# Projections of a paged-attention layer: order of the turned heads and of the next tile's input, five buffers for turned heads

## The edit

Turned heads get five buffers (`NO`) and five semaphores in place of two. On ScalarE `heads_high` moves from behind the squares of block n to ahead of the wait for block n. On VectorE `heads_low` moves from behind `rotate` of block n to ahead of it. The eight scaling steps of the next input run two to a block ahead of `rotate` (blocks 0 to 3) in place of one to a block behind it (blocks 0 to 7). `x_high` moves from the end of block 8 to the start of block 5, `x_low` from the end of block 9 to the start of block 6, `turn_x` from behind block 10 to behind block 9, and `keep_xt` stays at block 10.

```diff
-        NB, NR = 4, 4
+        NB, NR, NO = 4, 4, 5
-        turned = [sb(f"turned{i}", [P, 2 * D], F16) for i in range(2)]
+        turned = [sb(f"turned{i}", [P, 2 * D], F16) for i in range(NO)]
-        out_q = [sem(f"stored{i}") for i in range(2)]
+        out_q = [sem(f"stored{i}") for i in range(NO)]
+        XHIGH = 5
...
         def count(t, n):
-            return t * (ROT // 2) + n // 2
+            return t * (ROT // NO) + n // NO
...
     (tensor)
-                    if n == ROT and not is_tile(t, NT - 1):
+                    if n == ROT - 1 and not is_tile(t, NT - 1):
                         turn_x(t + 1, 1 - p)
...
     (scalar, heads_high)
-                after(act, out_q[n % 2], count(t, n) * 16)
+                after(act, out_q[n % NO], count(t, n) * 16)
...
     (scalar, body)
+                    if heads_at(t, n - 1):
+                        heads_high(*heads_at(t, n - 1))
+                    if n == XHIGH and not is_tile(t, NT - 1):
+                        x_high(t + 1, 1 - p)
                     act.wait_ge(blk_done, t * BLK + n + 1)
                     if n < ROT:
                         if n == 0:
                             after(act, root_in, t)
                         squares(t, n)
-                    if heads_at(t, n - 1):
-                        heads_high(*heads_at(t, n - 1))
...
-                    if n == ROT - 2 and not is_tile(t, NT - 1):
-                        x_high(t + 1, 1 - p)
...
     (vector, body)
-                    if n < ROT:
-                        rotate(t, p, n)
                     if heads_at(t, n - 1):
                         heads_low(*heads_at(t, n - 1))
-                    if n % 2 == 1:
-                        chunk_low(t, n // 2)
                     if not is_tile(t, NT - 1):
-                        if n <= XSTEPS:
-                            scale_step(t + 1, 1 - p, n)
-                        if n == ROT - 1:
+                        for step in range(2 * n, min(2 * n + 2, XSTEPS + 1)):
+                            scale_step(t + 1, 1 - p, step)
+                        if n == XHIGH + 1:
                             x_low(t + 1, 1 - p)
                         if n == ROT:
                             keep_xt(t + 1, 1 - p)
+                    if n < ROT:
+                        rotate(t, p, n)
+                    if n % 2 == 1:
+                        chunk_low(t, n // 2)
```

More of the change, by code:

```diff
@@ L755, in head_views @@
                 src = tq[n % 2][:, :].rearrange("p (h b s) -> p b h s", h=HB, b=BT)
-                dst = turned[n % 2][:, :].rearrange("p (b two h s) -> p b two h s", b=BT, two=2, h=HB)
+                dst = turned[n % NO][:, :].rearrange("p (b two h s) -> p b two h s", b=BT, two=2, h=HB)
                 return src, dst[:, :, 0], dst[:, :, 1]
             src = tq[n % 2][:, :].rearrange("p (h b s) -> p b h s", h=HB, b=BT)
-            dst = turned[n % 2][:, :].rearrange("p (b h two s) -> p b h two s", b=BT, two=2, h=HB)
+            dst = turned[n % NO][:, :].rearrange("p (b h two s) -> p b h two s", b=BT, two=2, h=HB)
             return src, dst[:, :, :, 0], dst[:, :, :, 1]
@@ L830, in store_heads @@
                 sp.wait_ge(low, idx + 1)
-                src = turned[n % 2][:, :]
+                src = turned[n % NO][:, :]
                 if n < QB:
@@ L838, in store_heads @@
                     src = src.rearrange("p (b c) -> p b c", b=BT)
-                sp.dma_start(dst, src).then_inc(out_q[n % 2], 16)
+                sp.dma_start(dst, src).then_inc(out_q[n % NO], 16)
             def store_values(t):
@@ L903, in _ @@
                 sp.wait_ge(c_out[i], 16 * NT * CHUNKS // 3)
-            for i in range(2):
-                sp.wait_ge(out_q[i], 16 * ((NT - 1) * ROT // 2))
+            for i in range(NO):
+                sp.wait_ge(out_q[i], 16 * ((NT - 1) * ROT // NO))
             sp.wait_ge(v_out, 16 * (NT - 1) * 4)
@@ L913, in _ @@
             store_values(NT - 1)
-            for i in range(2):
-                sp.wait_ge(out_q[i], 16 * (NT * ROT // 2))
+            for i in range(NO):
+                sp.wait_ge(out_q[i], 16 * (NT * ROT // NO))
             sp.wait_ge(v_out, 16 * NT * 4)
```

## The program it belongs to

```python
q = jnp.einsum('bsd,ed->bse', x, Wq).reshape(bsz, seqlen, HQ, D)    # 32 heads of 128
k = jnp.einsum('bsd,ed->bse', x, Wk).reshape(bsz, seqlen, HK, D)    # 8 heads
v = jnp.einsum('bsd,ed->bse', x, Wv).reshape(bsz, seqlen, HK, D)
q = _rmsnorm(q, q_norm_w); k = _rmsnorm(k, k_norm_w)                 # mean of squares over each head
q = _rope(q, pos); k = _rope(k, pos)                                 # rotation by tables of cos and sin
...                                                                  # keys and values from pages, softmax, output
```

## The kernel as it stood

| | |
|---|---|
| median of 3 runs | 2382.95 us (2371.11 to 2383.89) |
| profiled execution, its time | 2379.47 us |
| profiled execution, its span | 2377.8 us |
| TensorE busy | 2124.6 us (89%) |
| VectorE busy | 1706.7 us (72%) |
| ScalarE busy | 1489.5 us (63%) |
| GpSimd busy | 1072.9 us (45%) |
| the first and the last turn of a tile's input | at 225.9 and 856.9 us of the span |

### Profiler output for the unedited kernel

How to read it: one execution, slowest core, us unless ns; L and a number is a source line. 1 busy time by engine, 2 the same in 40 slices (tenths; PEclk the granted TensorE clock), 3 DMA queues, 4 the chain that set the end, 5 groups by cost and what they waited for, 6 DMA issues and landing times.

```text
span 2377.8 us, 62324 instructions
## 1 busy us (share of the span) xinstructions
PE 2124.6 (89%) x17328; PEld 1356.7 (57%) x17328; DVE 1706.7 (72%) x4445; ACT 1489.5 (63%) x4201; POOL 1072.9 (45%) x1841
## 2 busy tenths in 40 slices
PE   0886989989899995799998999998998999998999
PEld 0443444444444443567776776766776776776775
DVE  7786676767767674677776776776776776776774
ACT  0443666666666664667776776765775776776774
POOL 3342444444444443455444544544444544544542
PEclk9998999999999997999999999999998999999999
DMA  7884454555545448988887887876887887887882
GB/s 277 315 290 171 138 190 143 166 174 164 194 150 178 161 160 281 313 250 248 250 246 223 250 243 229 248 236 210 247 248 212 247 246 219 246 247 213 250 251 70
DMA packets 402162, 522.83 MB, mean 220 GB/s; under 512 B 50865, under 2 KB 297521, under 8 KB 399794
## 3 DMA queue, kind: packets, MB, share of 16 engines
q1 hardware_dynamic: 361010, 371.71, 50.2%
q0 software_dynamic: 40832, 147.34, 19.0%
HBM read 426.36 MB, written 92.54 MB: 218 GB/s over the span
## 4 chain that ended last, share of the span: by engine, by line
PE 52%; issue 4%; SPq 2%; DVE 2%; DMA 1%; POOL 0%; ACT 0%; DVEq 0%; POOLq 0%
PE att_y L1515 13%; PE att_scores L1469 13%; PE att_tr L1478 9%; PE att_o L1503 4%; PE att_o L1504 4%; PE att_o L1505 4%; SPq L95 1%; PE att_tr_new L1484 1%; PE att_o L1506 1%; PE att_scores L1470 1%; SPq L101 1%; DVE att_prob L1614 1%; DVE att_res L1643 0%; DMA att_values<-v_parts,att_idx 0%; DVE att_tpl L1638 0%
## 5 line engine op out<-in xcount | busy, mean ns | idle before, releaser
L1614 DVE CUSTOM_DVE_ANT_0 att_prob<-att_scores,att_mask 128x544 f32<-128x544 f32 x512 | 370.8, 724 | 337.0 <-PE att_scores L1470 263.8
L1546 ACT ACTIVATE att_tph<-att_tr 128x512 f16<-128x512 f32 x512 | 306.5, 599 | 374.7 <-PE att_tr L1478 372.9
L1415 POOL CAST att_parts<-wh 128x96 f16<-128x96 f32 x512 | 136.2, 266 | 623.4 <-DVE wh L1631 420.4
L1515 PE MATMUL att_y<-att_wo,att_ot 128*128 128x512 f16 x1536 | 409.7, 381 | 7.6 <-DVE att_res L1643 7.6
L1638 DVE TENSOR_TENSOR att_tpl<-att_tr,att_tph 128x512 f16<-128x512 f32 x512 | 349.6, 683 | 0.7 <-ACT att_tph L1546 0.5
L1478 PE MATMUL att_tr<-ident,wh 128*128 128x128 f32 x2048 | 331.9, 286 | 0.0
L1087 POOL TENSOR_TENSOR proj_rn<-proj_ra,proj_rb 128x512 f32<-128x512 f32 x128 | 162.6, 1271 | 322.3 <-DVE proj_rb L1212 322.3
L963 PE MATMUL proj_blk<-wh,proj_xt 128*128 128x512 f16 x768 | 296.0, 385 | 0.8 <-DVE proj_xt L1168 0.8
L965 PE MATMUL proj_blk<-wh,proj_xt 128*128 128x512 f16 x768 | 295.4, 385 | 0.0
L964 PE MATMUL proj_blk<-wl,proj_xt 128*128 128x512 f16 x768 | 295.4, 385 | 0.0
L1469 PE MATMUL att_scores<-wh 128*128 128x512 f16 x768 | 230.2, 390 | 63.4 <-issue 27.0
(11 more groups left out here) (195 smaller groups left out, 5235.5 us busy)
## 6 DMA issues: line engine op xcount, KB each, us to landing
wh<-k_parts SPq DMA_DIRECT2D x512, 128.0 KB
att_keys<-k_parts SPq DMA_DIRECT2D x512, 128.0 KB
q_parts<-proj_turned SPq DMA_DIRECT2D x128, 256.0 KB, 2.9
v_new_parts<-proj_vp SPq DMA_DIRECT2D x64, 256.0 KB, 3.0
wh<-q_parts SPq DMA_DIRECT2D x32, 512.0 KB
att_query<-q_parts SPq DMA_DIRECT2D x32, 512.0 KB
pro_ring<-in_w_t SPq DMA_DIRECT2D x12, 1024.0 KB
mix_wraw<-in_w_t POOLq DMA_DIRECT2D x24, 512.0 KB, 5.9
```

The costliest lines, as they stand in the source:

```text
L1515: last = mm(y_ps[:, :], ot[p][:, a, h, :], wo[:, h, w, :], start=(h == 0 and start), stop=(h == HQ - 1 and stop))
L1546: copy = lambda out, in_, **kw: nc.scalar.activation(out, in_, ACT.Copy, **kw)
L1614: v.tensor_tensor_reduce(out=prob[q][:, :], in0=sc[q], in1=mask[bi % 2][:, at:at + LK], scale=1.0, scalar=-3.0e38, op0=ALU.add, op1=ALU.ma ...
```

## Expected

TensorE was taken to bound the projections, with holes: 15 times 3.65, or 55 us, plus some 5 us of clock, less about 10 us for new waits, gives 50 us gained: 2333 us, range 2312 to 2366.

## On the chip

Faster: a run takes 3.3% less time than it did.

| | before | after |
|---|---|---|
| median | 2380.63 us (4 runs, 2371.11 to 2383.89) | 2298.6 us (4 runs, 2293.93 to 2299.93) |
| ratio, with its 95% interval | 1 | 0.9673 (0.9643 to 0.9703) |
| profiled execution, its time / its span | 2379.47 / 2377.8 us | 2293.93 / 2292.3 us |
| first to last matmul of line 963 (after: 964), the projections | 227.7 to 897.7, 670.0 us | 227.4 to 817.8, 590.4 us |
| TensorE busy in that stretch | 606.95 us of 670 | 577.63 us of 590 |

The kernel is 82 us faster, and 79.6 us of the 85.5 us between the two spans lie in the projections; no run isolates the other 5.9 us. A tile takes 590.4 / 16 = 36.9 us.

What follows compares the result with a forecast made beforehand.

Steps and rivals of the forecast that it cites:

- A floor of about 38 us a tile: TensorE in the projections: twelve blocks of 3.24 us make 38.9 us; two have no turn of heads, so about 38.
- Two idle times of 2.2 and 1.45 us a tile go: TensorE's waits for the input's split parts (2.2 us) and a free turned bank (most of 1.45 us) were to vanish.
- The bank's wait starts at a store: With two buffers ScalarE sits 1.62 us for a store, making the low part late; five buffers remove most of 1.45 us.
- The early input removes 2.2 us a tile, 33 us: Split parts ready some three blocks ahead of the input's turn remove TensorE's 2.2 us hole, 33 us over 15 tiles.
- A short wait for the normalised keys, about 10 us: TensorE may wait briefly for keys at a tile's start; about 10 us was taken off for new waits.
- Some 5 us of clock: Matmuls behind the input's hole last 0.63 us in place of 0.38 in some tiles; ending this gains some 5 us.
- The copy ahead of the squares delays the rotation: ScalarE's 0.60 us copy delays rotation in 160 blocks: 96 us lost against 50 won, 2429 us; slower by over 0.5%: 0.05.

## Looking back

### Why the gain was larger than predicted

The kernel went from 2380.6 to 2298.6 us (ratio 0.9673, 0.9643 to 0.9703). The prediction was 2333 us, 50 us faster, with a range of 2312 to 2366: the direction was right, the size was not, and the cause given for part of it was not the main one.

**The main cause.** The turned heads sit in one of two PSUM banks, and TensorE wants a bank again two blocks later. VectorE's low copy is the last reader. Before, it stood behind `rotate` of the next block, so it ended about when TensorE wanted the bank (at 704.63 us, when the load could have started beside the block's last matmul at 704.38). Ahead of `rotate` it ended 1.78 us before the load that wants the bank (550.46 and 552.24 us), provided that ScalarE's high copy is early too, and five buffers keep that copy from waiting for a store. With five buffers and both copies early, but the input as before, the kernel took 2307.7 us: this part alone brings 74 of the 82 us. With five buffers and the early input but only the low copy put back, the kernel took 2341.9 us: 43 of the 82 us are lost by that one place. With only the high copy put back it took 2325.2 us, and VectorE waited 116 us for the high part; early copies with two buffers took 2415.3 us, ScalarE waiting 186 us for stores ahead of the squares. It is a chain of three links, and the gain comes with the last.

**A floor of about 38 us a tile: the step that failed.** It rested on a block of 3.24 us from start to start, taken to be free of waits since no wait stood at its turn of heads, and so it put the time lost inside such blocks at nothing; it was some 23 us (an estimate, worked out with the clock below), the largest part of the 32 us by which the forecast fell short. The block was not free of waits: the weight load of its turn came at 704.75 us, 0.12 us behind the end of the low copy and only with the end of the block's last matmul (704.76 us). After the change the load starts together with that matmul, a block takes 3.03 us, and a tile 36.9. The lost overlap was counted as busy: TensorE's busy time in the projections fell from 606.95 to 577.63 us with as many records. Before, the load started with the block's last matmul at 25 of 158 turns, after at 143. The Trainium skill ("TensorE: Matmul & The Clock Gate", section "Step-by-step: what each phase is for") says that TensorE pulls a weight load ahead of running matmuls where it fills the background weight buffer or the row groups don't conflict; the trace after the change agrees (both start at 549.21 us), and the one before shows the load held back by the bank.

**Two idle times of 2.2 and 1.45 us a tile go: right in size.** TensorE's idle time in the projections fell by 50.7 us, against 55 in the sum less 10 for new waits. The waits ahead of the input's turn (32.8 us) and for low parts (21.8 us) both went. But the second went for another reason than was said, the place of the low copy, so that its size came out right was partly luck.

**The bank's wait starts at a store: mostly wrong.** With the input early and both copies in their old places, five buffers in place of two brought 17 us (2355.8 to 2338.9). ScalarE waited for no head store with five, yet TensorE still waited 22.8 us for low parts.

**The early input removes 2.2 us a tile, 33 us: overstated.** Alone it brought 25.7 us; on top of the five buffers and the early copies it brought 9.1 us (2307.7 to 2298.6). With the early copies the hole had already shrunk from 2.2 to 1.2 us, and with the input early TensorE meets a new wait at the start of a tile.

**A short wait for the normalised keys, about 10 us: right.** Within the tiles it rose from 1.3 to 11.9 us. With the input as before and everything else in place, none was listed within the tiles.

**Some 5 us of clock: about right.** Cut into stretches of 40 us from 230 us on, the projections before had a granted clock of 0.93 in the first, 0.96 in four others and 0.99 or more in the rest; after, the first had 0.96 and the rest 1.00. A stretch of 40 us at 0.96, mixed of full and half clock, has 3.2 us at half, which loses 1.6 us; four lose 6.4 us. So of the 29.3 us by which busy time fell some 6 are clock (an estimate from these clocks), and the 23 left are mostly the overlap: 118 more turns have it, which at 0.21 us each (3.24 less 3.03) is 25 us, an estimate.

**The copy ahead of the squares delays the rotation: the right danger, held off by the buffers.** With early copies and two buffers it came true (2415.3 us); with five ScalarE met no store in the way.

### What to carry to other kernels

Before a stretch is taken as a floor because no idle time stands in it, look whether the next weight load starts beside the last matmul or behind its end; a wait that ends while that matmul still runs counts as busy, and here some 23 us (the estimate above) lay in such waits. When a double-buffered bank frees late, follow it to its last reader and ask what stands ahead of that reader in program order: here that was a rotation that could wait, and more buffers for the stores alone gave 17 us where buffers and places together gave 57. And copies placed ahead of the work that others wait for need enough buffers first, or they put a store's wait on the path.

### What was not expected of the hardware

The mean of GpSimd's addition of the two products rose from 1271 to 1481 ns, with the same count of 128, while the mean of VectorE's split of a chunk fell from 1107 to 751 ns (96 each). After the change one addition of 1.62 us (540.21 to 541.83) overlaps a split of a chunk on VectorE of 0.74 us; in the trace before, an addition of 1.27 us overlapped such a split of 1.38 us (701.32 to 702.70). The two seem to slow each other, one or the other taking the loss. No run isolates it, and TensorE waited for no addition after the change.

The fall of the clock doesn't follow from the length of a hole alone. Before the change the 15 holes ahead of the input's turn lasted 2.00 to 2.29 us. Behind five of them (2.00, 2.15, 2.29, 2.12 and 2.21 us) seven matmuls of a block in a row took 0.63 us in place of 0.38, and the stretches of 40 us that hold these runs had a granted clock of 0.93 to 0.96. Behind the other ten (2.12 to 2.29 us) no matmul of a block was slow. What decides it stays open.
